# Five prefix blocks in rounded passes on split operands, and the first expert's Gelu ahead of the second half's exponential

## What was changed

Blocks 2 to 6 of half 1's prefix are multiplied as three rounded passes: ScalarE rounds each table block and each `xprev` block (`round_table`, `round_x`), VectorE subtracts for the tables' low piece (`split_tables`), GpSimd for the data's (`split_x`). The low pieces lie in the memory of `table` and `xprev`. The second drive sum moves from GpSimd to VectorE, the split of the expert weights is cut in two, half of it ahead of the first `enter`, and the loads of `xprev` half 1 and of the expert weights are issued earlier. Around the first expert, its Gelu moves ahead of half 1's exponential, the order on VectorE and GpSimd is changed, and some filler passes are dropped.

```diff
             return ctx.enter_context(nc.semaphore(name))
+
+        def rounded_view(name, *shape):
+            with nc.sbuf_tensor(name, list(shape), F32R) as view:
+                return view
...
         rpow = sb("rpow", P, P)
+        tableT_low = rounded_view("tableT_low", P, NCH, 2, P)
         table = sb("table", P, NCH, 2, P)
         tableT = sb("tableT", P, NCH, 2, D)
+        tableT_high = sb("tableT_high", P, NCH, 2, D, dtype=F32R)
         tsum = sb("tsum", P, 2)
...
         xT = sb("xT", P, 2, HT)
+        x_low = rounded_view("x_low", P, 2, NCH, HT)[:, 1]
         xprev = sb("xprev", P, 2, NCH, HT)
+        x_high = rounded_view("x_high", P, NCH, HT)
         l2_high = sb("l2_high", P, 2, HT, dtype=F32R)
         l2_low = sb("l2_low", P, 2, HT, dtype=F32R)
+        z = sb("z", P, NS, D)
+        outT2 = sb("outT2", P, 2, HT)
         x_in = sb("x_in", P, NS, D)
...
         post = sb("post", P, 2, 4, HALF, P)
-        outT2 = sb("outT2", P, 2, HT)
-        z = sb("z", P, NS, D)
         st = sb("st", P, 4, NS, 6)
...
+        def sum_drive(engine, q):
+            r = [by_seq(rot[:, q, n, :]) for n in range(4)]
+            engine.tensor_tensor(drive[:, q, 0], r[0], r[1], ALU.add)
+            engine.tensor_tensor(drive[:, q, 1], r[2], r[3], ALU.subtract).then_inc(drive_done, 1)
+
         @block.sync
...
                 sp.dma_start(xprev[:, 0, j, :], xprev_d[0, j]).then_inc(xprev_loaded[0][j], 16)
+            for j in range(NCH):
+                sp.dma_start(xprev[:, 1, j, :], xprev_d[1, j]).then_inc(xprev_loaded[1][j], 16)
             sp.dma_start(win[:, 2:5, :], win_d[:, 2:5, :]).then_inc(wrest_loaded, 16)
+            sp.dma_start(ew1[:], ew1_d).then_inc(ew1_loaded, 16)
             sp.dma_start(mixw[:], mixw_d).then_inc(mix_loaded, 16)
             sp.dma_start(x_in[:], x_d).then_inc(x_loaded, 16)
-            for j in range(NCH):
-                sp.dma_start(xprev[:, 1, j, :], xprev_d[1, j]).then_inc(xprev_loaded[1][j], 16)
             sp.dma_start(attw[:], attw_d).then_inc(att_loaded, 16)
-            sp.dma_start(ew1[:], ew1_d).then_inc(ew1_loaded, 16)
             sp.dma_start(ew2[:], ew2_d).then_inc(ew2_loaded, 16)
...
-            def sum_drive(q):
-                pool.wait_ge(rot_done, q + 1)
-                r = [by_seq(rot[:, q, n, :]) for n in range(4)]
-                g.tensor_tensor(drive[:, q, 0], r[0], r[1], ALU.add)
-                g.tensor_tensor(drive[:, q, 1], r[2], r[3], ALU.subtract).then_inc(drive_done, 1)
-
+            def split_x(j):
+                pool.wait_ge(x_high_done, j - 1)
+                g.tensor_tensor(x_low[:, j, :], xprev[:, 1, j, :], x_high[:, j, :].bitcast(F32), ALU.subtract).then_inc(x_low_done, 1)
             def sum_xb():
+                pool.wait_ge(prefix_ps, 2)
                 pool.wait_ge(x_loaded, 16)
...
-            def qk_products(q):
+            def qk_products(q, seqs):
                 pool.wait_ge(qk_done, 2 * q + 2)
-                for s in POOL_S[q]:
+                for s in seqs:
                     qk_product(g, s).then_inc(qk_pool, 1)
...
-            sum_drive(0)
-            sum_drive(1)
+            pool.wait_ge(bias_ready, 1)
+            split_x(2)
+            split_x(3)
+            pool.wait_ge(rot_done, 1)
+            sum_drive(g, 0)
+            pool.wait_ge(ew1_low_done, 1)
+            for j in range(4, NCH):
+                split_x(j)
             sum_xb()
...
             rstd_xh(1)
-            qk_products(0)
+            qk_products(0, POOL_S[0])
             rstd_x1(1)
             pv_products(0)
-            qk_products(1)
+            qk_products(1, POOL_S[1][:2])
             rstd_xh2(0)
+            qk_products(1, POOL_S[1][2:])
             pv_products(1)
...
-            def split_ew1():
+            def split_ew1(first, last):
                 dve.wait_ge(ew1_high_done, 1)
-                v.scalar_tensor_tensor(ew1_low[:], ew1[:], vec("l2w"), ew1_high[:].bitcast(F32), ALU.mult, ALU.subtract).then_inc(ew1_low_done, 1)
+                e = slice(first, last)
+                v.scalar_tensor_tensor(ew1_low[:, e], ew1[:, e], vec("l2w"), ew1_high[:, e].bitcast(F32), ALU.mult, ALU.subtract).then_inc(ew1_low_done, 1)
+
+            def split_tables(first, last):
+                dve.wait_ge(table_high_done, last - 2)
+                j = slice(first, last)
+                v.tensor_tensor(tableT_low[:, j], tableT[:, j], tableT_high[:, j].bitcast(F32), ALU.subtract).then_inc(table_low_done, 1)
...
             enter_bias(0)
+            split_tables(2, NCH - 1)
+            dve.wait_ge(rot_done, 2)
+            sum_drive(v, 1)
+            split_tables(NCH - 1, NCH)
+            split_ew1(0, 4)
             enter(0)
...
             enter_bias(1)
-            split_ew1()
+            split_ew1(4, NE)
             enter(1)
...
             scores_products(1)
-            scores_sums(1, 0)
             scores_pool_sum(1, 0)
...
             scores_pool_sum(1, 1)
-            scores_pool_sum(1, 2)
             normalise_xh2()
-            scores_shift(1)
+            scores_sums(1, 0)
             split_l2(0, 0)
...
             copy_l2T(0)
+            scores_pool_sum(1, 2)
+            scores_shift(1)
+            top_logit(0)
             softmax(1)
-            top_logit(0)
             gate(0)
+            values_sum(1, 4)
+            values_sum(1, 5)
             values_products(1)
-            for s in (7, 4, 5, 6):
-                values_sum(1, s)
+            values_sum(1, 7)
+            values_sum(1, 6)
             stats_h2(1)
...
+            def round_table(j):
+                a.activation(tableT_high[:, j].rearrange("p m d -> p (m d)"), table_bank[j % 2][:, 0:2 * P], ACT.Copy).then_inc(table_high_done, 1)
+
+            def round_x(j):
+                act.wait_ge(xprev_loaded[1][j], 16)
+                a.activation(x_high[:, j, :], xprev[:, 1, j, :], ACT.Copy).then_inc(x_high_done, 1)
+
...
-            def round_ew1():
-                act.wait_ge(ew1_loaded, 16)
-                a.activation(ew1_high[:], ew1[:], ACT.Copy, scale=vec("l2w")).then_inc(ew1_high_done, 1)
-                act.wait_ge(att_loaded, 16)
-                a.activation(router_scaled[:], router_w, ACT.Copy, scale=vec("l2w")).then_inc(router_done, 1)
-
             act.wait_ge(quarter_ready, 1)
...
                 copy_table(j)
+                if j >= 2:
+                    round_table(j)
+                    round_x(j)
+            act.wait_ge(ew1_loaded, 16)
+            a.activation(ew1_high[:], ew1[:], ACT.Copy, scale=vec("l2w")).then_inc(ew1_high_done, 1)
             act.wait_ge(wrest_loaded, 16)
...
             preload(1, ACT.Gelu)
-            round_ew1()
+            act.wait_ge(att_loaded, 16)
+            a.activation(router_scaled[:], router_w, ACT.Copy, scale=vec("l2w")).then_inc(router_done, 1)
             act.wait_ge(bias_ready, 1)
...
             normalise_x1(1)
+            preload(3, ACT.Gelu_apprx_tanh)
             copy_h2(0)
...
             evac_l2(0, 1)
+            gelu_expert(0, 0)
+            preload(2, ACT.Exp)
             exp_scores(1)
+            tanh_gates(0)
             preload(3, ACT.Gelu_apprx_tanh)
-            gelu_expert(0, 0)
-            tanh_gates(0)
             gelu_expert(0, 1)
...
                     pe.wait_ge(tableT_done, j - 1)
+                if j >= 4:
+                    pe.wait_ge(table_high_done, j - 3)
                 bk = table_bank[j % 2]
...
                 pe.wait_ge(tableT_done, NCH if q else j + 1)
+                if q:
+                    pe.wait_ge(table_high_done, NCH - 2)
                 for part in range(2):
                     last = t.matmul(bank[q][part], tableT[:, j, part, :], xprev[:, q, j, :], start=(j == 0), stop=(j == NCH - 1))
+                if j == NCH - 1:
+                    last.then_inc(prefix_ps, 1)
+
+            def prefix_by_parts(j):
+                pe.wait_ge(x_low_done, j - 1)
+                pe.wait_ge(table_high_done, NCH - 2)
+                pe.wait_ge(table_low_done, 2 if j == NCH - 1 else 1)
+                for part in range(2):
+                    th, tl = tableT_high[:, j, part, :], tableT_low[:, j, part, :]
+                    t.matmul(bank[1][part], th, x_low[:, j, :], start=False, stop=False)
+                    t.matmul(bank[1][part], tl, x_high[:, j, :], start=False, stop=False)
+                    last = t.matmul(bank[1][part], th, x_high[:, j, :], start=False, stop=(j == NCH - 1))
                 if j == NCH - 1:
...
                     t.matmul(bank[0][1][:, m:m + 1], ew1[:, m // NF, m % NF * P:m % NF * P + P], vec("l2b"), start=True, stop=True)
-                    keep_warm(bank[part][0], 1)
+                    if part == 0 or m % 2 == 0:
+                        keep_warm(bank[part][0], 1)
                 if part:
...
                     pe.wait_ge(l2T_done, 2 * q + 2)
+                if q == 0:
+                    pe.wait_ge(ew1_low_done, 1 + e // 4)
```

(9 more changed lines are left out.)

## The program it belongs to

```python
x = L0_attn_x                                    # (8, 1024, 128)
u = einsum('btd,edh->ebth', x, W_in) + b_in      # in_r, in_i, o
h = associative_scan(lam, gamma * (in_r + i in_i))   # over the 1024 positions
out = h.real @ W_mid[0] - h.imag @ W_mid[1] + b_mid + o
y = layernorm(gelu(out @ w1 + w1_b) @ w2 + w2_b + out) * ln_g + ln_b
x1 = layernorm(x + y)
a = x1 + attention(layernorm(x1))                # 16 heads, 4 kv heads, causal
l2 = layernorm(a) * ln2_w + ln2_b
gate = softmax(l2 @ router.T); keep the top 2
out = layernorm(x1 + a + sum_e gate_e * (gelu(l2 @ w1[e]) @ w2[e]))
```

## Baseline

| what | value |
|---|---|
| median of 3 runs | 144.59 us (144.09 to 144.64) |
| the profiled execution, time | 144.55 us |
| its span, slowest core | 142.6 us (cores 141.0 to 142.6) |
| TensorE busy | 123.8 us, 87% |
| VectorE busy | 103.5 us, 73% |
| ScalarE busy | 64.8 us, 45% |
| GpSimd busy | 51.5 us, 36% |
| granted TensorE clock, mean of a core | 0.971 to 0.994 |
| Gelu of one 128x512 tile on ScalarE | mean 0.700 us |

### Profiler output for the unedited kernel

How to read it: one execution, slowest core, us unless ns; L and a number is a source line. 1 busy time by engine, 2 the same in 40 slices (tenths; PEclk the granted TensorE clock), 3 DMA queues, 4 the chain that set the end, 5 groups by cost and what they waited for, 6 DMA issues and landing times. The chain is left out here.

```text
span 142.6 us, 2045 instructions; the slowest of 8 cores (141.0 to 142.6 us)
## 1 busy us (share of the span) xinstructions
PE 123.8 (87%) x646; PEld 90.5 (63%) x646; DVE 103.5 (73%) x356; ACT 64.8 (45%) x141; POOL 51.5 (36%) x58
## 2 busy tenths in 40 slices
PE   0099999999999979596989999999999999999910
PEld 0044544444444728394779799999787999999900
DVE  2899999089989996998999989934178981014492
ACT  4004212840002228577654776646973466664300
POOL 7000007930000024454996069933810073330032
PEclk9999999999999999999999999999999999999995
DMA  4979999700000000000000000000000011000002
GB/s 61 249 273 335 301 316 337 299 14 5 0 0 0 0 0 2 0 0 0 5 2 0 0 0 5 0 0 0 2 0 7 0 37 37 0 5 0 0 0 74
DMA packets 4186, 8.43 MB, mean 59 GB/s; under 512 B 464, under 2 KB 1616, under 8 KB 3920
## 3 DMA queue, kind: packets, MB, share of 16 engines
q1 hardware_dynamic: 4176, 8.31, 18.6%
HBM read 7.78 MB, written 0.52 MB: 58 GB/s over the span
## 5 line engine op out<-in xcount | busy, mean ns | idle before, releaser
L1167 PEld LDWEIGHTS rest<-ew,xprev 128*128 128x128 f32 x240 | 28.9, 192 | 1.7 <-issue 0.7
L1167 PE MATMUL rest<-ew,xprev 128*128 128x128 f32 x240 | 29.3, 275 | 0.3 <-ACT post L917 0.3
L1023 PE MATMUL sums<-xprev,tableT 128*128 128x512 f32 x56 | 25.1, 594 | 0.0
L926 ACT ACTIVATE xprev<-sums,hidden_bias 128x512 f32<-128x512 f32 x30 | 20.0, 700 | 8.6 <-PE sums L1149 8.6
L717 DVE SCALAR_TENSOR_TENSOR z<-rest,gates,z 128x128 f32<-128x128 f32 x28 | 8.0, 343 | 17.2 <-PE rest L1167 13.9
L314 POOL TENSOR_TENSOR rs<-var_eps,minus_half 128x4 f32<-128x4 f32 x8 | 8.1, 1012 | 28.7 <-DVE var_eps L565 28.7
L1023 PEld LDWEIGHTS sums<-xprev,tableT 128*128 128x128 f32 x56 | 10.2, 190 | 10.6 <-issue 10.5
L342 POOL TENSOR_TENSOR z<-z,post 128x512 f32<-128x512 f32 x8 | 10.2, 1272 | 9.8 <-ACT post L917 9.5
L1147 PE MATMUL sums<-l_high,ew_low 128*128 128x512 f32 x30 | 13.1, 438 | 0.0
L1005 PE MATMUL rest<-xT,win 128*128 128x512 f32 x8 | 6.6, 1007 | 7.2 <-DMA xT<-xT_dram 7.2
L1149 PE MATMUL sums<-l_high,ew_high 128*128 128x512 f32 x30 | 11.8, 394 | 0.0
(11 more groups left out here) (208 smaller groups left out, 243.7 us busy)
## 6 DMA issues: line engine op xcount, KB each, us to landing
xprev<-xprev_dram SPq DMA_DIRECT2D x14, 256.0 KB, 8.8
ew<-ew_dram SPq DMA_DIRECT2D x2, 1024.0 KB, 15.3
xT<-xT_dram SPq DMA_DIRECT2D x2, 256.0 KB, 5.7
x_in<-x_dram SPq DMA_DIRECT2D x1, 512.0 KB, 9.7
mixw<-mixw_dram SPq DMA_DIRECT2D x1, 384.0 KB, 8.7
out<-z SPq DMA_DIRECT2D x3, 128.0 KB, 1.8
win<-win_dram SPq DMA_DIRECT2D x1, 192.0 KB, 7.3
attw<-attw_dram SPq DMA_DIRECT2D x1, 164.0 KB, 11.6
```

Of the source, the lines that this page charges most:

```text
L926: a.activation(hT[:, q, e % 2, f, :], h_bank(q, e, f), ACT.Gelu_apprx_tanh, bias=hidden_bias[:, m:m + 1]).then_inc(hT_done, 1)
L1023: last = t.matmul(bank[q][part], tableT[:, j, part, :], xprev[:, q, j, :], start=(j == 0), stop=(j == NCH - 1))
L1167: last = t.matmul(moe_bank(q, e, n)[:, cols(n)], hT[:, q, e % 2, f, cols(n)], ew2[:, e, f, :], start=(f == 0), stop=(f == NF - 1))
```

## Expected

TensorE bounds the kernel through the second half's prefix, then VectorE from the second entry to the first expert. A 0.8 us gain less 0.2 takes about 0.6 to 0.7 off 144.59: 143.9 us, range 142.7 to 144.9.

## Timing with the edit

Slower: a run takes 1.4% more time than it did.

The changed kernel takes 146.4 us where the kernel before takes 144.4 us: slower, ratio 1.0142 (95% interval 1.0108 to 1.0176). The median of its four runs is 148.61 us, because two of them took 150.8 and 150.9; the ratio leaves these two out. The profiled execution took 146.44 us.

What follows compares the result with a forecast made beforehand.

Steps and rivals of the forecast that it cites:

- The rounded blocks: Second half's prefix on TensorE: blocks of 1.39 us instead of 1.74; five save 1.75 us, ending near 39.1 instead of 40.85.
- The second entry on VectorE: VectorE, entry of the second half: begins about 40.1 instead of 40.92 us, a 0.8 us gain carried down its chain.
- the first entry: VectorE, first half's entry: added work fills 3.86 us idle before 29.01; the entry slips about 0.9 us, to 29.9.
- ScalarE's rounding of the expert weights: Ahead of the first half's entry: 1.99 us, behind ten more roundings, ending near 28.6; half the weight split waits for it.
- The Gelu ahead of the exponential: First expert starts about 1.4 us earlier; two 1.28 us loads delay the second Gelu, TensorE waits about 1.6, expert 2 gains nothing.
- The second half's softmax: Around the first expert: softmax and gates come 1.4 to 2.2 us later.
- The 0.2 us that the second half's attention was to cost: TensorE at the second half's attention: its later start may hold TensorE 0.2 us.
- The strongest way to the other side: Softmax delayed further, second half's attention over 1.2 us after TensorE wants it: about 145.2 us; no chance of its own given.

## Afterwards

### Why the prediction was wrong

The forecast was 143.9 us, 0.6 to 0.7 us faster; the kernel was slower by 1.4%, at 146.4 us. **The main cause is that TensorE was made faster ahead of a VectorE chain that was not.** The prefix (the products that fold the earlier positions in) ended earlier, and the saved time became idle time of TensorE in front of the first half's transposes, 1.25 to 1.87 us instead of 0.63 to 0.66. The granted clock fell to half behind it on three of eight cores, and GpSimd's addition of `x_in` and `mixw`, tied to the end of the faster prefix, landed on VectorE's chain on five. The cores show the prices: 140.7 to 140.9 us without either, 142.9 and 143.1 with the collision, 144.3 to 144.7 with both. Three runs take the two apart. With five more filler passes in the gap and the collision left in, the time went from 1.014 to 0.993 of the kernel before (145.8 us); with the addition moved out of the way and the gap left in, it was 1.021 (148.7 us); with both mended it was 0.985, 144.3 us where the kernel before took 146.85 beside it.

Point by point:

- *The rounded blocks shorten the second prefix by 1.75 us.* Nearly right, 1.6 us. On core 7 the two prefixes took 25.2 us before and 23.6 after (from the start of the first block to the start of TensorE's next work).
- *The second entry on VectorE (eight instructions of 0.54 us that put the second half's prefix into the scan) comes 0.8 us earlier, and this is carried to the end.* This is the step of the sum that failed first. The times were read from the slowest core, whose prefix had started at 15.51 us; on the other seven it started at 13.96 to 14.58. There the first entry began at 27.4 to 28.1 us, not 29.0, and VectorE had 2.2 to 2.4 us to spare (cores 6 and 7), not 3.86. The added work (two table splits, a drive sum, half the weight split) fills VectorE without a gap to 29.1 us, so the first entry slips by 1.0 to 1.8 us on these cores and the gain of the prefix is used up: on core 7 the second entry went from 39.51 to 39.27, on core 0 from 39.32 to 39.38. What holds the first entry is VectorE's own added work, 3.9 us from 25.2 us on, and not ScalarE's rounding of the expert weights, which the forecast let end near 28.6 us and which ended at 26.9 to 28.0. Even the cores that met neither loss gained little: 140.7 to 140.9 us, where cores 5 to 7 of the kernel before took 141.0 to 141.3.
- *GpSimd was left out.* The diff gave its addition of 128x1024 (2.39 us) a new wait for the second prefix, and the forecast put no cost on what it meets there. On five cores VectorE's bias instruction, a small addition ahead of the second entry that takes 0.17 us, took 2.32, and the second entry began at 41.40 to 41.51 us instead of 39.24 to 39.38. The Trainium skill has this rule in "SBUF — State Buffer", section "SBUF: two separate sides": of a VectorE operation with two SBUF inputs and a GpSimd operation that reads SBUF, whichever starts first holds the shared port pair and the other blocks. The trace agrees in both directions: 2.32 us for the bias instruction where the addition came first, 2.88 us for the addition where VectorE came first, and with the wait taken out, so that the addition ran beside the first half's scan, 3.33 us for two multiplications that take 1.29.
- *TensorE's freed time was put at nothing.* The forecast let VectorE limit the gain and set no price on the time that TensorE then waits. It had one. On core 7 the filler passes ahead of the first half's transposes began 1.05 us earlier than before and the transposes, which wait for VectorE's chain, 0.24: the rest is idle time. Over the eight profiles of this study, of 34 cores with a gap of 1.19 to 1.87 us ahead of the first half's transposes 20 lost the clock right behind it, and of 30 cores with 0.97 us or less none did. A fall lasted some 3.4 us, or 13.7 to 17; on core 0 of the kernel with the addition moved it brought the span to 146.9 us, where cores without a fall took 140.7 to 141.1. The reverse shows that the gap does it without the rounded passes: the kernel before with one filler pass instead of six had a gap of 1.79 to 1.80 us, lost the clock behind it on five of eight cores, and took 147.9 us at the least, where the kernel before took 146.85 in the median. The Trainium skill, "TensorE: Matmul & The Clock Gate", section "What's actually happening", says that the gate passes 1.2 or 2.4 GHz by how busy the engine has lately been; the trace agrees, with 0.5 granted behind the gap.
- *The Gelu ahead of the exponential starts the first expert 1.4 us earlier and then loses it to two table loads.* Right in the main. On core 7 the first expert began at 76.93 instead of 78.74 us, TensorE waited 1.35 us (1.6 forecast) for the second Gelu, and expert 2's passes began at 84.01 instead of 84.18. The second half's softmax ended 1.9 us later and the first half's gates 1.0 (1.4 to 2.2 forecast). With this part undone the time was 148.91 us against 148.73, the addition moved in both. The 0.2 us that the second half's attention was to cost did not come: its transposes began without a wait, at 93.56 us instead of 93.74.
- *The strongest way to the other side* was named as a late softmax. It was the wrong place; the losses begin 20 and 40 us earlier.

What stays open: which cores lose the clock, and for how long. Cores with the same gap in the same run differ (cores 1 and 6 of the changed kernel, 1.87 and 1.86 us), and no run here tells why. Nor does a gap of this size decide by itself: ahead of the second half's projections, near 65 to 69 us, TensorE idled 1.19 to 1.26 us in the kernel before, where four of eight cores lost the clock, and 1.07 to 1.56 us in the changed kernel, where none did.

### What to carry to other kernels

Before an engine is made faster, ask who takes its result and what fills the time that it saves: if the next engine's chain sets the pace, the saved time turns into a gap, and on TensorE the gap can cost more than the saving (here a fall cost 1.5 us in the changed kernel and up to 6 with the addition moved, where the prefix had saved 1.6), so filler has to grow with it. A transfer of work or a new wait on GpSimd is to be laid beside VectorE's timeline at that very moment, instruction by instruction, since 0.1 us decides who blocks whom. And a chain is read on several cores: the slowest one may be slow for a reason of its own, here a start 0.9 to 1.5 us later, and then its spare time is not that of the others.

### What the runs showed of the hardware that was not expected

- A collision is not always seen at the same instruction: with 0.03 us between GpSimd's start and VectorE's bias instruction, the bias instruction passed in 0.17 us and the split behind it took 3.26 us instead of 1.28.
- The entry's instructions, which read one operand from PSUM, took 0.54 us each beside the same addition, in the kernel before and in the kernels with the addition moved, so the addition costs nothing there.
- The kernel before has falls of its own: on cores 0, 1, 2 and 4 the granted clock was 0.5 for some 3.4 us between 65 and 70 us. These cores took 141.9 to 142.4 us, and cores 5 to 7, without a fall there, 141.0 to 141.3. Core 3, without a fall either, took 142.6: its prefix started 0.9 to 1.5 us later than the others'.
- In the six experiments two or four of cores 4 to 7 had a granted clock of 0.81 somewhere between 18 and 39 us, in the dense prefix, and cores 0 to 3 never; it was 0.81 there on no core of the profiles before and after.
